# A graph network and a mixture of experts on one core: GpSimd's order within a step, its row scatters spread over five steps, and the low halves of the expert weights on the vector engine

## The chip, the core and the metric

The kernel runs on one core of a Trainium2 chip. A core has engines that each take their own list of instructions in order and wait for one another through semaphores: PE (matmul), DVE (vector), ACT (activations, copies), POOL (GpSimd) and SP (which only issues DMAs here). The metric is device microseconds of one execution; three runs of the kernel before took 917.93, 919.96 and 920.1 us, median 919.96 us.

## The reference

`x` is 16 graphs of 512 nodes with 128 features, `adj` a 512x512 0/1 matrix for each graph. First comes a five-layer gated graph network on the normalised `x`, then a top-2 mixture of 16 experts on the normalised sum. Cut to what is computed:

```python
A = (adj != 0)
h = layernorm(x)
for l in range(5):
    agg = einsum('bij,bid->bjd', A, h @ weight[l])
    r, z = sigmoid(agg @ w_ih_rz.T + h @ w_hh_rz.T + b)
    n = tanh(agg @ w_ih_n.T + b_in + r * (h @ w_hh_n.T + b_hn))
    h = (1 - z) * n + z * h
x = x + h * nodemask
y = layernorm(x)
logits = y @ gate_w + gate_b; top 2 of 16; softmax of the two
moe = sum_k w_k * (relu(y @ w1[e_k] + b1[e_k]) @ w2[e_k] + b2[e_k])
out = x + layernorm(y + moe) * gamma + beta
```

## The kernel before, in words

Products are made to full float32 accuracy from two halves: every operand is kept as a high half (rounded by a copy on ACT) and a low half (value minus high half), and three matmuls take the place of one (`mm3`).

**The graph network** takes the 16 graphs in G = 8 groups of S = 2. A group is ST = 10 steps; step k works on graph k % 2 and layer k // 2, so that while one graph's gates are computed on ACT and DVE, PE is at the other graph. The ten steps are written out for the first group, stand in a hardware loop for groups 1 to 6 (`groups`, L305: one body, run six times, five branches back), and are written out again for the last group. In PE's step the fused products of step k come first (they need `agg_lo`, the low half of the aggregate, from DVE, L1012), then the aggregation for step k+1 (L603, L606), then `hidden_gates` for step k+1 (L576 to L578: nine matmuls, 2.1 us), the first of which needs `h_lo`, the low half of the state, from POOL (`low_part`, L473). DVE's step is a chain: `t_sb` (L1164, needs r from ACT), the low half of the transposed state (L1174 or L1008), `t_sb` again (L1179), `d_sb` (L1184, needs n from ACT), `agg_lo` (L1012), `d_sb` (L1189), `h` (L1192), with extra work in between by a table. At steps 0 and 9 the extra work is `post_x1` (L1020), which adds the result of a graph to x.

**The work that rides along.** While group g is computed, the mixture's routing of group g-1 is: normalise, gate, choose two experts, find each row's place, and scatter the rows into a table in HBM, by 8 indirect DMAs (4 chunks x 2 choices) a graph that POOL issues (`send_rows`, L489). POOL's step before is, in this order: powers for the norms (`rstd_of`, L466, in steps 1, 2 and 8), in step 9 a wait until all rows of the group before have landed (`sent`), `low_part` of the state two steps on, then the scatters, by a table `SEND`: four each in steps 4, 5, 6 and 7.

**The first group** also prepares the expert weights: eight pieces of 128x1024 (`LOADS`) are loaded through two buffers, ACT copies the high half (in its step k, at the end), POOL subtracts to get the low half (`split_lo`, L498) in step k after `low_part`; `experts_split` tells SP that the buffer is free for the piece after next.

**The mixture** follows for the last 300 us (tiles of sorted rows, two matmul layers, scatter back, final norm); the change leaves its code as it is.

Of the kernel before, what the change touches and what calls it, by code (L numbers as in the profile page):

```python
# [16 lines left out]
FP32 = mybir.dt.float32  # L17
# [4 lines left out]
ALU = mybir.AluOpType  # L22
# [7 lines left out]
def build(nc, x, adj, nodemask, weight, w_ih, w_hh, b_ih, b_hh, gate_w, gate_b, w1, b1, w2, b2, gamma, beta, out):  # L30
    B, N, D = x.shape
    L = weight.shape[0]
    E, _, F = w1.shape
    K = 2
    C = N // P
    FC = F // P
    T = B * N
    S = 2
    G = B // S
    ST = S * L  # L40
# [11 lines left out]
    LOADS = 8  # L52

    dispatched = nc.dram_tensor("dispatched", [E * REGION + P, ROW], FP32, kind="Internal").ap()
# [3 lines left out]
    with ctx:  # L58
        def sb(name, shape, dt=FP32):
            return ctx.enter_context(nc.sbuf_tensor(name, shape, dt))  # L60

        def sem(name):
            return ctx.enter_context(nc.semaphore(name))
# [49 lines left out]
        payload = [sb(f"payload{s}", [P, C, K, ROW]) for s in range(S)]  # L113
# [11 lines left out]
        slots = [sb(f"slots{s}", [P, C * K], U32) for s in range(S)]  # L125
# [67 lines left out]
        expert_hi_ready = sem("expert_hi_ready")  # L193
        experts_split = sem("experts_split")
# [22 lines left out]
        row_sent = [sem(f"row_sent{s}") for s in range(S)]  # L217
# [15 lines left out]
        def post_index(g, s):  # L233
            return g * S + s
# [22 lines left out]
        POST_NORM, PREP_NORM = {1: 0, 2: 1}, {3: 0, 9: 1}  # L257
        POST_T, POST_GATE, POST_COUNT = {2: 0, 3: 1}, {3: 0, 4: 1}, {4: 0, 6: 1}
        POST_COPY, POST_WEIGHT = {2: 0, 3: 1}, {4: 0, 6: 1}
        SEND = {4: (0, 0), 5: (0, 1), 6: (1, 0), 7: (1, 1)}  # L260
        assert S == 2 and ST == 10
        CONSTS = 16
        ROUTE_STARTS = (0, 2, 5, 8)
# [7 lines left out]
                       5: ["logits 1"], 6: ["chosen 1"], 7: ["places 1", "slots 1", "ends"],  # L271
                       8: ["map 0"], 9: ["map 1"], 10: ["map 2", "map 3"], 11: ["map"]}
        LAST_NORM, LAST_COPY, LAST_WEIGHT = 1, {0: 0, 4: 1}, {3: 0, 7: 1}
        LAST_SEND = {2: (0, 0), 4: (0, 1), 7: (1, 0), 9: (1, 1)}
        assert LATE_MAP < SLOTS

        def w_piece(i):
# [6 lines left out]
        def before(g, k, first, last):  # L284


            if k == 0 and first:
                return None
            return g * ST + (k - 1), (k - 1) % S, (g if k else g - 1), (k - 1) % ST >= ST - S, not (last and k > 0)

        def expert_parts(i):

            half = i % (LOADS // 2)
            if i < LOADS // 2:
                return w1_hi[:, half * 1024:(half + 1) * 1024], w1_lo[:, half * 1024:(half + 1) * 1024]
            return tuple(w2_parts[:, half * 8:half * 8 + 8, part, :] for part in range(2))

        def raw_piece(i):
            return raw[i % 2] if i < LOADS // 2 else raw[i % 2].rearrange("p (a d) -> p a d", d=D)
# [136 lines left out]
        def _(pool):  # L436
# [26 lines left out]
            def rstd_of(i, summed, norm, powered, ready):  # L463

                pool.wait_ge(summed, i + 1)
                pool.tensor_tensor(norm[:, :, 1], norm[:, :, 1], exponent[:, :], ALU.pow).then_inc(powered, 1)  # L466
                pool.wait_ge(powered, i + 1)
                pool.tensor_tensor(norm[:, :, 0], norm[:, :, 0], norm[:, :, 1], ALU.mult).then_inc(ready, 1)

            def low_part(s, i):  # L470

                pool.wait_ge(h_hi_ready, i + 1)
                pool.tensor_tensor(h_lo[s], h[s][:, :], h_hi[s].bitcast(FP32), ALU.subtract).then_inc(h_lo_ready, 1)  # L473

            def rstd1_of(g, s):
                rstd_of(post_index(g, s), norm1_ready, norm1[s], power1_ready, rstd1_ready)

            def rstd2_of(g, s):
                rstd_of(post_index(g, s), norm2_ready, norm2[s], power2_ready, rstd2_ready)

            def send_rows(g, s, half):

                i = post_index(g, s)
                pool.wait_ge(consts_set, 4)
                pool.wait_ge(slots_ready, i + 1)
                pool.wait_ge(gate_weight_ready, i + 1)
                for c in range(half * C // 2, (half + 1) * C // 2):
                    for k in range(K):
                        pool.indirect_dma_start(  # L489
                            out=dispatched[:, :],  # L490
                            out_offset=bass.IndirectOffsetOnAxis(ap=slots[s][:, c * K + k:c * K + k + 1], axis=0),
                            in_=payload[s][:, c, k, :], in_offset=None).then_inc(row_sent[s], 16)

            def split_lo(i):

                hi, lo = expert_parts(i)
                pool.wait_ge(expert_hi_ready, i + 1)
                pool.tensor_tensor(lo, raw_piece(i), hi.bitcast(FP32), ALU.subtract).then_inc(experts_split, 1)  # L498

            def step(g, k, first, last):  # L500
                if not first and k in POST_RSTD:
                    rstd2_of(g - 1, POST_RSTD[k])
                if not last and k in PREP_RSTD:
                    rstd1_of(g + 1, PREP_RSTD[k])
                if not last and not first and k == ST - 1:
                    sent(g)
                if not (last and k >= ST - S):
                    low_part(k % S, g * ST + k + S)
                if not first and k in SEND:
                    send_rows(g - 1, *SEND[k])  # L510
                if first and k < LOADS:
                    split_lo(k)
                if first and k == LOADS:
                    pool.wait_ge(loaded_bias, 32)
                    pool.tensor_copy(bias_hi[:, :], bias_raw[:, :]).then_inc(bias_split_hi, 1)
                    pool.wait_ge(bias_split_hi, 1)
                    pool.tensor_tensor(bias_raw[:, :], bias_raw[:, :], bias_hi[:, :].bitcast(FP32), ALU.subtract).then_inc(bias_split, 1)

            def sent(g):

                for s in range(S):
                    pool.wait_ge(row_sent[s], g * C * K * 16)
# [21 lines left out]
            def send_results(p, static, turn):  # L544
# [6 lines left out]
                for j in range(2):  # L551
                    pool.indirect_dma_start(  # L552
                        out=result[:, :], out_offset=bass.IndirectOffsetOnAxis(ap=slot[u][:, j, D + 1:D + 2].bitcast(U32), axis=0),
                        in_=res[u][:, j, :], in_offset=None, bounds_check=K * T - 1, oob_is_err=False).then_inc(res_sent[u], 16)
                if static in LAST_SEND:
                    send_rows(G - 1, *LAST_SEND[static])

# [411 lines left out]
        def _(dve):  # L969
            v = dve  # L970
# [185 lines left out]

            PARTS = ("logits", "chosen", "places", "slots")

            def step(g, k, first, last):
                st = g * ST + k  # L1160
                s = k % S
                halves_of = [slice(i * N // 2, (i + 1) * N // 2) for i in range(2)]
                v.wait_ge(r_ready, st + 1)
                v.scalar_tensor_tensor(t_sb[:, :], ps_hn[:, :], cols[:, 5:6], r_sb[:, :], ALU.add, ALU.mult).then_inc(rh_done, 1)  # L1164
                if first and k == 1:
                    v.wait_ge(loaded_x, 16)
                    v.wait_ge(loaded_consts, 64)
                    v.wait_ge(consts_set, CONSTS)
                previous = before(g, k, first, last)
                if previous:  # L1170
                    pst, ps, pg, last_layer, followed = previous
                    if not last_layer:
                        v.wait_ge(ht_hi_ready, pst + 3)
                        v.tensor_tensor(ht_lo[ps], ps_t[:, :].rearrange("p (c d) -> p c d", c=C), ht_hi[ps].bitcast(FP32), ALU.subtract).then_inc(ht_lo_ready, 1)  # L1174
                    elif followed:
                        prepared(pg + 1, ps, pst + 2)
                v.wait_ge(in_done, st + 1)
                v.wait_ge(rh_done, st + 1)
                v.tensor_tensor(t_sb[:, :], ps_in[:, :], t_sb[:, :], ALU.add).then_inc(pre_n_ready, 1)  # L1179
                extras(g, k, "a", first, last)  # L1180

                for i, half in enumerate(halves_of):
                    v.wait_ge(n_ready, st * 2 + i + 1)
                    v.tensor_tensor(d_sb[:, half], h[s][:, half], n_sb[:, half], ALU.subtract).then_inc(d_ready, 1)  # L1184
                if not (last and k == ST - 1):
                    split_agg(st + 1)
                for i, half in enumerate(halves_of):
                    v.wait_ge(d_ready, st * 2 + i + 1)
                    v.tensor_tensor(d_sb[:, half], d_sb[:, half], z_sb[:, half], ALU.mult).then_inc(zd_ready, 1)  # L1189
                for i, half in enumerate(halves_of):  # L1190
                    v.wait_ge(zd_ready, st * 2 + i + 1)
                    v.tensor_tensor(h[s][:, half], n_sb[:, half], d_sb[:, half], ALU.add).then_inc(h_ready, 1)  # L1192
                extras(g, k, "b", first, last)

            v.wait_ge(loaded_x0, 16)
# [120 lines left out]
```

## Time and profile before

| | |
|---|---|
| runs (us) | 917.93, 919.96, 920.1; median 919.96 |
| profiled execution | span 918.1 us from its first to its last instruction; no time of its own stands beside it |
| busy | PE 828.7 us (90%), DVE 745.5 (81%), ACT 547.3 (60%), POOL 521.7 (57%) |
| groups 1 to 6 | some 73.5 us a round |
| chain that ended last | PE 28%, issue 24%, POOL 21%, DVE 18% of the span |

The chain is followed back from the last instruction to what released each step; "issue" in it is time in which an engine waited for nothing that the profile shows. A wait counts for the run's time only where it is in the way of the engine that sets the pace, so the tables of waits are read for one stretch and one engine at a time.

### The profile page before, as it was taken

The numbers are of one execution on the slowest core, as the hardware profiler recorded it, in microseconds if no ns is written. First come the engines' busy times: TensorE is split into PE (matmuls) and PEld (weight loads), VectorE is DVE, ScalarE is ACT, GpSimd is POOL, SyncE is SP. The second block draws the span as 40 slices with busy tenths as digits, with TensorE's granted clock in tenths as the row PEclk, the third lists the DMA queues.
The fourth block names the chain that finished last, engine by engine and source line by source line (L and its number), as shares of the span: only waits on it lengthen the run. The fifth ranks groups of instructions, "written<-read, shape, count | busy, mean of one in ns | idle before, by whom it ended". The sixth has DMA issues, their size and how long they took to land.

```text
span 918.1 us, 17888 instructions
## 1 busy us (share of the span) xinstructions
PE 828.7 (90%) x4642; PEld 675.5 (74%) x4643; DVE 745.5 (81%) x2437; ACT 547.3 (60%) x1096; POOL 521.7 (57%) x570
## 2 busy tenths in 40 slices
PE   6988999899999999999989999949979999995873
PEld 4666887687777778778768778739879999995331
DVE  5889989789799888978978988976865777774697
ACT  5665776585675676667567667535443455454584
POOL 3355328335535634823832742662878888887596
PEclk9999999999999999999999999979998999998897
DMA  9424101300300200210220100012334333320773
GB/s 294 116 70 149 58 1 37 104 0 26 113 0 20 89 30 12 81 47 3 70 67 0 35 12 1 30 43 69 91 102 115 101 100 101 91 72 24 219 224 105
DMA packets 77199, 67.09 MB, mean 73 GB/s; under 512 B 8833, under 2 KB 63021, under 8 KB 77132
## 3 DMA queue, kind: packets, MB, share of 16 engines
q1 hardware_dynamic: 68272, 49.39, 18.5%
q0 software_dynamic: 8704, 16.93, 5.2%
q14 instruction: 49, 0.40, 0.1%
q8 instruction: 18, 0.29, 0.1%
q10 hardware_dynamic: 156, 0.07, 0.0%
HBM read 44.07 MB, written 23.28 MB: 73 GB/s over the span
## 4 chain that ended last, share of the span: by engine, by line
PE 28%; issue 24%; POOL 21%; DVE 18%; ACT 3%; SPq 3%; DMA 2%; DVEq 0%; POOLq 0%; ACTq 0%
POOL dispatched L489 11%; POOL halves L473 6%; PE bank L797 4%; DVE d_sb L1184 3%; PE bank L576 3%; PE bank L759 2%; PE bank L578 2%; PE bank L577 2%; DVE t_sb L1179 2%; PE bank L747 2%; POOL norm L466 2%; SPq L362 2%; DVE norm L1290 2%; POOL result L552 2%; PE bank L749 1%
## 5 line engine op out<-in xcount | busy, mean ns | idle before, releaser
L473 POOL TENSOR_TENSOR halves<-h,halves 128x512 fp32r<-128x512 f32 x80 | 103.4, 1292 | 256.4 <-ACT halves L821 255.7
L489 POOL DMA_INDIRECT dispatched<-payload,slots x128 | 137.1, 1071 | 35.1 <-issue 35.1
L873 ACT ACTIVATE r_sb<-bank,bias_rz 128x512 f32<-128x512 f32 x80 | 54.8, 685 | 141.4 <-PE bank L578 141.4
L929 ACT ACTIVATE adj_raw<-bank 128x512 f32<-128x512 f32 x72 | 43.0, 598 | 107.7 <-PE bank L750 107.7
L576 PE MATMUL bank<-halves,w_hh_hi 128*128 128x512 f32 x240 | 95.6, 398 | 9.5 <-POOL halves L473 9.5
L821 ACT ACTIVATE halves<-bank 128x256 fp32r<-128x256 f32 (+1 forms) x188 | 93.0, 515 | 11.1 <-PE bank L769 8.8
L578 PE MATMUL bank<-halves,w_hh_hi 128*128 128x512 f32 x240 | 95.0, 396 | 0.0
L577 PE MATMUL bank<-halves,w_hh_lo 128*128 128x512 f32 x240 | 94.8, 395 | 0.0
L603 PE MATMUL bank<-edges_all,halves 128*128 128x512 f32 x320 | 89.9, 403 | 0.0
L606 PE MATMUL bank<-edges_all,halves 128*128 128x512 f32 x320 | 87.2, 394 | 0.4 <-DVE halves L1174 0.4
L889 ACT ACTIVATE n_sb<-t_sb,cols 128x256 f32<-128x256 f32 x160 | 72.6, 502 | 22.9 <-DVE t_sb L1179 20.3
L1164 DVE SCALAR_TENSOR_TENSOR t_sb<-bank,cols,r_sb 128x512 f32<-128x512 f32 x80 | 59.8, 747 | 29.9 <-ACT r_sb L873 29.5
L821 ACT ACTIVATE agg_hi<-bank 128x512 fp32r<-128x512 f32 x116 | 69.1, 595 | 21.9 <-PE bank L606 18.8
L576 PE MATMUL bank<-agg_lo,w_fused_hi 128*128 128x512 f32 x160 | 65.4, 408 | 16.7 <-DVE agg_lo L1012 16.7
L1184 DVE TENSOR_TENSOR d_sb<-h,n_sb 128x256 f32<-128x256 f32 x160 | 75.5, 509 | 4.9 <-ACT n_sb L889 4.2
L466 POOL TENSOR_TENSOR norm<-norm,exponent 128x4 f32<-128x4 f32 x48 | 56.0, 1168 | 40.2 <-DVE norm L989 28.7
L606 PEld LDWEIGHTS bank<-edges_all,halves 128*128 128x128 f32 x320 | 59.5, 188 | 16.0 <-DVE halves L1174 2.9
L1012 DVE TENSOR_TENSOR agg_lo<-bank,agg_hi 128x512 fp32r<-128x512 f32 x80 | 54.9, 687 | 17.6 <-ACT agg_hi L821 16.9
L603 PEld LDWEIGHTS bank<-edges_all,halves 128*128 128x128 f32 x320 | 58.4, 189 | 12.0
L577 PE MATMUL bank<-agg_hi,w_fused_lo 128*128 128x512 f32 x160 | 63.5, 397 | 0.0
L578 PE MATMUL bank<-agg_hi,w_fused_hi 128*128 128x512 f32 x160 | 63.5, 397 | 0.0
L576 PEld LDWEIGHTS bank<-halves,w_hh_hi 128*128 128x128 f32 x240 | 45.1, 188 | 23.1 <-POOL halves L473 12.2
(218 smaller groups left out, 2449.4 us busy)
## 6 DMA issues: line engine op xcount, KB each, us to landing
adj_raw<-in_adj SPq DMA_DIRECT2D x16, 1024.0 KB, 5.2
edges_all<-result SPq DMA_DIRECT2D x32, 256.0 KB, 3.1
adj_raw<-dispatched SPq DMA_DIRECT2D x120, 65.0 KB, 1.9
payload<-in_L_ffn_w SPq DMA_DIRECT2D x8, 512.0 KB, 3.6
out_x<-adj_raw SPq DMA_DIRECT2D x16, 256.0 KB, 2.2
dispatched<-payload,slots POOLq DMA_INDIRECT x128
h<-dispatched SPq DMA_DIRECT2D x24, 65.0 KB
dispatched<-pad SPq DMA_DIRECT2D x17, 65.0 KB
```

What stands on the lines that cost most here:

```text
L466: pool.tensor_tensor(norm[:, :, 1], norm[:, :, 1], exponent[:, :], ALU.pow).then_inc(powered, 1)
L473: pool.tensor_tensor(h_lo[s], h[s][:, :], h_hi[s].bitcast(FP32), ALU.subtract).then_inc(h_lo_ready, 1)
L489: pool.indirect_dma_start(out=dispatched[:, :], out_offset=bass.IndirectOffsetOnAxis(ap=slots[s][:, c * K + k:c * K + k + 1], axis=0), in_ ...
L576: pe.matmul(ps, lhsT=w_hi, rhs=v_lo, start=start, stop=False)
L577: pe.matmul(ps, lhsT=w_lo, rhs=v_hi, start=False, stop=False)
L578: return pe.matmul(ps, lhsT=w_hi, rhs=v_hi, start=False, stop=stop)
L603: pe.matmul(ps_agg[:, :], lhsT=ht_hi[s][:, c, :], rhs=edges[s][:, c, :], start=(c == 0), stop=False)
L606: last = pe.matmul(ps_agg[:, :], lhsT=ht_lo[s][:, c, :], rhs=edges[s][:, c, :], start=False, stop=(c == C - 1))
L821: return act.activation(o, i, ACT.Copy)
L889: act.activation(n_sb[:, half], t_sb[:, half], ACT.Tanh, bias=cols[:, 2:3]).then_inc(n_ready, 1)
L1164: v.scalar_tensor_tensor(t_sb[:, :], ps_hn[:, :], cols[:, 5:6], r_sb[:, :], ALU.add, ALU.mult).then_inc(rh_done, 1)
L1184: v.tensor_tensor(d_sb[:, half], h[s][:, half], n_sb[:, half], ALU.subtract).then_inc(d_ready, 1)
```

## The change

Three things. (1) In POOL's step `low_part` now comes ahead of the scatters and of the wait for landed rows (`sent`), which goes to the end of step 9; it still stands behind the powers. (2) In groups 1 to 6 the sixteen scatters go out over five steps: three in steps 4 and 5, four in step 6, two in step 7, four in step 8. The last group keeps four each in steps 4 to 7 (`SEND_SOON`), and the scatters of the mixture's stage keep their places. (3) In the first group the low halves of the expert weights are made by DVE, at the end of its step k, instead of POOL.

```diff
-        SEND = {4: (0, 0), 5: (0, 1), 6: (1, 0), 7: (1, 1)}
+        SEND = {4: [(0, (0, 1, 2))], 5: [(0, (3, 4, 5))], 6: [(0, (6, 7)), (1, (0, 1))],
+                7: [(1, (2, 3))], 8: [(1, (4, 5, 6, 7))]}
+        SEND_SOON = {4: [(0, range(4))], 5: [(0, range(4, 8))], 6: [(1, range(4))], 7: [(1, range(4, 8))]}
...
-            def split_lo(i):
-
-                hi, lo = expert_parts(i)
-                pool.wait_ge(expert_hi_ready, i + 1)
-                pool.tensor_tensor(lo, raw_piece(i), hi.bitcast(FP32), ALU.subtract).then_inc(experts_split, 1)
...
                 if not last and k in PREP_RSTD:
                     rstd1_of(g + 1, PREP_RSTD[k])
+                if not (last and k >= ST - S):
+                    low_part(k % S, g * ST + k + S)
+                if not first:
+                    for s, n in (SEND_SOON if last else SEND).get(k, []):
+                        send_rows(g - 1, s, n)
                 if not last and not first and k == ST - 1:
                     sent(g)
-                if not (last and k >= ST - S):
-                    low_part(k % S, g * ST + k + S)
-                if not first and k in SEND:
-                    send_rows(g - 1, *SEND[k])
-                if first and k < LOADS:
-                    split_lo(k)
...
+            def split_expert(i):
+
+                hi, lo = expert_parts(i)
+                v.wait_ge(expert_hi_ready, i + 1)
+                v.tensor_tensor(lo, raw_piece(i), hi.bitcast(FP32), ALU.subtract).then_inc(experts_split, 1)
...
                     v.wait_ge(zd_ready, st * 2 + i + 1)
                     v.tensor_tensor(h[s][:, half], n_sb[:, half], d_sb[:, half], ALU.add).then_inc(h_ready, 1)
+                if first and k < LOADS:
+                    split_expert(k)
                 extras(g, k, "b", first, last)
```

POOL in the loop of groups 1 to 6, from step 7's scatters to the branch back, before (`halves` is the low half, `norm<-norm,exponent` the power, `dispatched` a scatter):

```order
L489 DMA dispatched<-payload,slots 133248x130 [waits gate_weight_ready,slots_ready,consts_set]
L489 DMA dispatched<-payload,slots 133248x130 x3
L465 REGISTER_ALU
L466 TENSOR_TENSOR norm<-norm,exponent 128x4 [waits norm1_ready]
L468 TENSOR_TENSOR norm<-norm 128x4 [waits power1_ready]
L472 REGISTER_ALU
L473 TENSOR_TENSOR halves<-h,halves 128x512 [waits h_hi_ready]
L522 ISA
L472 REGISTER_ALU [waits row_sent1,row_sent0]
L473 TENSOR_TENSOR halves<-h,halves 128x512 [waits h_hi_ready]
L305 REGISTER_ALU
L305 COMPARE_BRANCH
```

The same stretch after:

```order
L490 DMA dispatched<-payload,slots 133248x130 [waits gate_weight_ready,slots_ready,consts_set]
L490 DMA dispatched<-payload,slots 133248x130
L467 REGISTER_ALU
L468 TENSOR_TENSOR norm<-norm,exponent 128x4 [waits norm1_ready]
L470 TENSOR_TENSOR norm<-norm 128x4 [waits power1_ready]
L475 TENSOR_TENSOR halves<-h,halves 128x512 [waits h_hi_ready]
L490 DMA dispatched<-payload,slots 133248x130 [waits gate_weight_ready,slots_ready,consts_set]
L490 DMA dispatched<-payload,slots 133248x130 x3
L475 TENSOR_TENSOR halves<-h,halves 128x512 [waits h_hi_ready]
L516 ISA
L307 REGISTER_ALU [waits row_sent1,row_sent0]
L307 COMPARE_BRANCH
```

Two scatters instead of four stand ahead of step 8's low half, four stand behind it, and the wait for landed rows stands at the branch instead of ahead of step 9's low half.

DVE in the first group, from step 0's `d_sb` to step 1's second `t_sb`, before:

```order
L1184 TENSOR_TENSOR d_sb<-h,n_sb 128x256 [waits n_ready] x2
L1012 TENSOR_TENSOR agg_lo<-bank,agg_hi 128x512 [waits agg_hi_ready]
L1189 TENSOR_TENSOR d_sb<-d_sb,z_sb 128x256 [waits d_ready] x2
L1192 TENSOR_TENSOR h<-n_sb,d_sb 128x256 [waits zd_ready] x2
L1164 SCALAR_TENSOR_TENSOR t_sb<-bank,cols,r_sb 128x512 [waits r_ready]
L1174 TENSOR_TENSOR halves<-bank,halves 128x512 [waits consts_set,ht_hi_ready,loaded_consts,loaded_x]
L1179 TENSOR_TENSOR t_sb<-bank,t_sb 128x512 [waits rh_done,in_done]
```

And after:

```order
L1184 TENSOR_TENSOR d_sb<-h,n_sb 128x256 [waits n_ready] x2
L1006 TENSOR_TENSOR agg_lo<-bank,agg_hi 128x512 [waits agg_hi_ready]
L1189 TENSOR_TENSOR d_sb<-d_sb,z_sb 128x256 [waits d_ready] x2
L1192 TENSOR_TENSOR h<-n_sb,d_sb 128x256 [waits zd_ready] x2
L1157 TENSOR_TENSOR w_lo<-payload,w_hi 128x1024 [waits expert_hi_ready]
L1164 SCALAR_TENSOR_TENSOR t_sb<-bank,cols,r_sb 128x512 [waits r_ready]
L1174 TENSOR_TENSOR halves<-bank,halves 128x512 [waits consts_set,ht_hi_ready,loaded_consts,loaded_x]
L1179 TENSOR_TENSOR t_sb<-bank,t_sb 128x512 [waits rh_done,in_done]
```

One row more a step, eight in all, and all of DVE's later code stands eight instructions further on.

DVE where its loop of groups 1 to 6 begins, before (a wait on a semaphore alone, between L1008 and L1179, is not printed):

```order
L305 ISA
L1164 SCALAR_TENSOR_TENSOR t_sb<-bank,cols,r_sb 128x512 [waits r_ready]
L1007 REGISTER_ALU
L1008 TENSOR_TENSOR halves<-xn,halves 128x512 [waits ht_hi_ready]
L1179 TENSOR_TENSOR t_sb<-bank,t_sb 128x512 [waits rh_done,in_done]
L1017 ISA
L1020 ISA [waits t_done]
L1020 ISA
L1020 SCALAR_TENSOR_TENSOR x<-bank,cols,x 128x128
```

After, the same rows stand there under shifted line numbers, eight instructions further from the program's start; L305 is the target of the branch back, and the first L1020 is the eighth instruction of the body, with the wait that is not printed counted.

## Rows read from the trace of the kernel before

**Rows 1.** The page: span; instruction DMA queue (packets, MB, share of 16 engines).
```profile
span 918.1 us, 17888 instructions
...
q14 instruction: 49, 0.40, 0.1%
```
**Rows 2.** Waits of PE, first group (us in total, times, longest).
```profile
PE bank L576 <- DVE agg_lo L1012: 8.3, 8, 1.6
```
**Rows 3.** Waits of PE, groups 1 to 7.
```profile
PE bank L576 <- POOL halves L473: 9.5, 6, 1.6
PE bank L576 <- DVE agg_lo L1012: 8.4, 5, 1.8
```
**Rows 4.** Timeline of POOL, end of group 2 (start us, duration us, instruction, idle before).
```profile
239.31 0.98 POOL L489 DMA_INDIRECT dispatched<-payload,slots  x1 [0.30 <-issue]
240.31 1.04 POOL L466 TENSOR_TENSOR norm<-norm,exponent 128x4 f32<-128x4 f32 x1
...
241.77 1.26 POOL L473 TENSOR_TENSOR halves<-h,halves 128x512 fp32r<-128x512 f32 x1
```
**Rows 5.** Timeline of PE, the same stretch.
```profile
240.43 1.08 PE L606 MATMUL bank<-edges_all,halves 128*128 128x512 f32 x4
243.08 0.50 PE L576 MATMUL bank<-halves,w_hh_hi 128*128 128x512 f32 x1 [1.57 <-POOL halves L473]
...
253.95 0.50 PE L576 MATMUL bank<-agg_lo,w_fused_hi 128*128 128x512 f32 x1 [1.56 <-DVE agg_lo L1012]
```
**Rows 6.** Timeline of ACT, the same stretch.
```profile
239.11 0.59 ACT L821 ACTIVATE halves<-bank 128x512 fp32r<-128x512 f32 x1
...
246.19 0.69 ACT L873 ACTIVATE r_sb<-bank,bias_rz 128x512 f32<-128x512 f32 x1 [2.51 <-PE bank L578]
```
**Rows 7.** Line 305, 242 to 247.5: durations in ns, first and last start.
```profile
L305 ACTq COMPARE_BRANCH  x1: 45/45/45, 242.4 to 242.4; - x1
L305 ACTq FUSED_REGOPS  x1: 50/50/50, 242.6 to 242.6; - x1
...
L305 DVEq COMPARE_BRANCH  x1: 63/63/63, 243.8 to 243.8; - x1
L305 DVEq FUSED_REGOPS  x1: 63/63/63, 246.6 to 246.6; - x1
```
**Rows 8.** Chain that ended last, after that branch (start us, us, what).
```profile
247.79 0.07 DVEq L1017
...
251.26 0.09 DVEq L1020
```
**Rows 9.** Instruction queue: from 244 to 254.5 us; from 244 to 318 us, one round.
```profile
q14 instruction: 3, 0.02, 0.7%
...
q14 instruction: 5, 0.04, 0.2%
```
**Rows 10.** Timeline of DVE, group 3's first step, after the branch back.
```profile
251.50 1.12 DVE L1020 SCALAR_TENSOR_TENSOR x<-bank,cols,x 128x128 f32 x4 [2.60 <-issue]
```
**Rows 11.** Timeline of DVE, group 1's first step, reached without a branch back.
```profile
102.33 1.12 DVE L1020 SCALAR_TENSOR_TENSOR x<-bank,cols,x 128x128 f32 x4
103.37 0.75 DVE L1184 TENSOR_TENSOR d_sb<-h,n_sb 128x256 f32<-128x256 f32 x2
```
**Rows 12.** Timeline of all engines, a step of the first group.
```profile
47.69 2.99 DVE L1184 TENSOR_TENSOR d_sb<-h,n_sb 128x256 f32<-128x256 f32 x2 [0.58 <-ACT n_sb L889]
47.81 2.58 POOL L498 TENSOR_TENSOR w_lo<-payload,w_hi 128x1024 fp32r<-128x1024 f32 x1
...
48.20 0.60 ACT L821 ACTIVATE agg_hi<-bank 128x512 fp32r<-128x512 f32 x1
...
51.34 0.50 PE L576 MATMUL bank<-agg_lo,w_fused_hi 128*128 128x512 f32 x1 [1.07 <-DVE agg_lo L1012]
...
53.06 0.75 DVE L1164 SCALAR_TENSOR_TENSOR t_sb<-bank,cols,r_sb 128x512 f32<-128x512 f32 x1 [0.44 <-ACT r_sb L873]
```
**Rows 13.** Groups by form: busy us, mean ns of one.
```profile
L1272 DVE TENSOR_TENSOR adj_raw<-adj_raw,gamma_sb 128x512 f32<-128x512 f32 x16 | 10.9, 680 | 2.0 <-ACT adj_raw L842 2.0
```

More of the change, by code:

```diff
@@ L273, in build @@
         LAST_NORM, LAST_COPY, LAST_WEIGHT = 1, {0: 0, 4: 1}, {3: 0, 7: 1}
-        LAST_SEND = {2: (0, 0), 4: (0, 1), 7: (1, 0), 9: (1, 1)}
+        LAST_SEND = {2: (0, range(4)), 4: (0, range(4, 8)), 7: (1, range(4)), 9: (1, range(4, 8))}
         assert LATE_MAP < SLOTS
@@ L479, in rstd2_of, with send_rows @@
                 rstd_of(post_index(g, s), norm2_ready, norm2[s], power2_ready, rstd2_ready)
-            def send_rows(g, s, half):
+            def send_rows(g, s, copies):
                 i = post_index(g, s)
@@ L486, in send_rows @@
                 pool.wait_ge(gate_weight_ready, i + 1)
[L487 to L492, printed above, removed]
-            def split_lo(i):
-                hi, lo = expert_parts(i)
-                pool.wait_ge(expert_hi_ready, i + 1)
-                pool.tensor_tensor(lo, raw_piece(i), hi.bitcast(FP32), ALU.subtract).then_inc(experts_split, 1)
+                for n in copies:
+                    pool.indirect_dma_start(
+                        out=dispatched[:, :],
+                        out_offset=bass.IndirectOffsetOnAxis(ap=slots[s][:, n:n + 1], axis=0),
+                        in_=payload[s][:, n // K, n % K, :], in_offset=None).then_inc(row_sent[s], 16)
             def step(g, k, first, last):
```

## The prediction

> **What bounds the kernel now.** The table of waits comes first, for PE alone, one stretch at a time. PE is busy nine tenths of the span, so in the graph network a step lasts as long as PE's matmuls, plus what PE waits. In the first group PE waits eight times for `agg_lo` from DVE, 8.3 us in all [rows 2]. In groups 1 to 7 it waits six times for the low half from POOL, 9.5 us, and five times for `agg_lo`, 8.4 us [rows 3]: once a round each. These three sums, 26.2 us, are all that the change can reach; the mixture's 300 us keep their code. The timelines then show each kind once.
>
> Step 8's low half: POOL ends the fourth scatter of step 7 at 240.29, computes a power, and starts the low half at 241.77 [rows 4]. ACT had the high half ready at 239.70 [rows 6]. PE was through with the aggregation at 241.51 and starts the gates at 243.08, 1.57 us late [rows 5]. So POOL's queue, not its data, is late.
>
> The branch back: line 305 shows, engine by engine, the branch and the first instruction of the next round. ACT takes 0.2 us between them, DVE 2.8 us (243.8 to 246.6) [rows 7]. Then DVE stands still again: L1017 at 247.79, the next instruction, L1020, only at 251.26 [rows 8], with nothing in the profile that it waits for [rows 10], and PE gets `agg_lo` 1.56 us late [rows 5]. In that stretch the instruction queue moves three packets, and five in the whole round [rows 9]; a packet of it is 0.40 MB / 49 = 8 KB [rows 1]. In the first round, reached without a branch, L1020 follows without a gap [rows 11]. I read this as code that is fetched: after the branch one piece, and, seven instructions on, the next piece, which the sequencer reaches before it is there. The eighth instruction of the body begins a piece.
>
> The first group: DVE's pair of `d_sb` takes 2.99 us beside POOL's split of 2.58 us [rows 12], and 0.75 us where POOL is quiet [rows 11]. `agg_lo` is queued behind it, and PE waits 1.07 us a step.
>
> **The change part by part.**
>
> *Term A, step 8's low half.* Two scatters fewer stand ahead of it: 2 x 1.28 us (0.98 and the gap of 0.30, [rows 4]). The low half could start 2.5 us earlier, but needs the high half of 239.70: it starts there, ends at 241.0, before PE's 241.51. All six waits go: 9.5 us. The four scatters behind it run from about 241.1 to 246.3; step 9's low half is wanted a step of some 7 us after step 8's, about 247. If DVE's edges work, which falls there, stretches a scatter by a microsecond, it is a little late: I take 0.15 us x 6 = 0.9 us off, between 0 and 0.5 x 6 = 3. The wait for landed rows moves to the branch: the last scatter is issued by 246.3 and lands within a few microseconds; behind that wait in POOL's queue is only the next round's first low half, wanted a step later, about 254. Steps 4 to 7 lose scatters or keep four. The powers stay ahead of the low half; that costs nothing, since step 8's takes 1.46 us up to the low half [rows 4] and now starts 2.56 us earlier, at 237.75, to end at 239.2, still ahead of the high half.
>
> *Term B, the branch back.* What is late next once A's 1.57 us are gone? PE reaches step 0 that much earlier and ACT's r, ready at 246.88 before [rows 6], is ready at 245.3; DVE is back from its branch only at 246.6, a time that hangs on DVE's own branch and not on PE. If DVE's fetches stayed as they are, A would be lost again at five of six rounds. They don't stay: the eight split instructions stand in DVE's list ahead of the loop, and everything behind moves by eight. Seven instructions of the body now stand ahead of the boundary between two pieces; eight later, the whole start of the body, branch target too, lies behind it. The stall at L1020 goes for certain if the reading is right, and the loop touches one piece fewer. Whether the branch itself still fetches depends on how many pieces DVE keeps: ACT's shorter body stays resident, DVE's does not. The five packets of a round are DVE's, since ACT's branch needs none; so before, a round uses five pieces (seven instructions in the first, three more for the rest of the body, one fetched ahead), and after, one fewer. I take it that four fit, because what failed was five. Then five waits of PE go, 8.4 us. From the other side: nothing gained, and of A's 1.57 us only 0.3 a round kept (DVE starts at 246.6 in place of 246.9).
>
> *Term C, the first group.* POOL loses eight splits of 2.5 us, DVE gets them. The trace has no such instruction on DVE; its nearest row is a product of two SBUF tiles of 512 columns at 0.68 us [rows 13], so 1024 columns cost at most twice that, 1.36; the other end is POOL's 2.58 [rows 12]. I take 1.3. Without POOL's split `d_sb` ends 2.24 us earlier, and `agg_lo` waits for ACT's `agg_hi`, done at 48.80 [rows 12]; it ends at 49.5, where PE was free at 51.34 - 1.07 = 50.27. That leaves 0.77 us. The split stands behind `h` and ends about 52.2; the next `t_sb` was at 53.06 [rows 12] and moves up with PE's step to 52.0. It is 0.2 us late, inside the 0.77. Three steps have more in the way (stats before it, or the normalisation on ACT that delays the high half): up to 0.5 us each come back, partly. So C = 8.3 - 0.3 = 8.0 us, between 5 (three quarters of a microsecond late in every other step) and 9.5 (a step also loses the slow first matmul after a wait). The buffers are freed at about the same place in a step, so the loads stay covered.
>
> *Sum.* 9.5 - 0.9 + 8.4 + 8.0 = 25.0 us. On the profiled execution: 918.1 - 25.0 = 893.1 [rows 1]. The median of the runs stands 1.9 us above that span, so I forecast 919.96 - 25.0 = 895.0 us.
>
> **The rivals.**
>
> *M: DVE's branch still misses.* Then DVE is back at 246.6 where r is ready at 245.3; of the 1.3 us a slack like the 0.77 that C finds takes most, PE waits some 0.5 us. One piece of code later, in step 3, the sequencer again reaches a boundary that nothing prefetched, stands 3.4 us (as in rows 8), and what is queued on DVE by then (an estimate of 2.4 us: `agg_lo` at 0.68 and pairs at 0.75) covers all but 1.0 of it. A round gains 1.57 + 1.68 - 0.5 - 1.0 = 1.75 us, times five, plus 1.57 for the round with no branch behind it, less the 0.9, plus C: 17.4 us, 902.5. For it: a DVE body that missed before. Against it: one piece fewer. The Trainium skill, "Runtime: NRT & Kernel Launch", section "Instruction fetch mechanics", says that a taken branch whose target is not in the current 2-page window forces a fetch, with 16 KiB pages; by it this rival would be the forecast, 902.5. The 8 KB packets of rows 1 are not its pages, and ACT's branch in rows 7 fetched nothing.
>
> *S: position plays no part.* The stall at L1020 has another cause and stays behind the branch. Then a round recovers 0.3 us of A at five branches: 1.5 + 1.57 - 0.9 + 8.0 = 10.2, 909.8. For it: the packets are counted, not tied to an engine. Against: rows 11 show the same instruction without a gap.
>
> *Z: no change.* With the split at 1.3 us PE has 0.57 us of its 0.77 left, so each microsecond of split above 1.9 costs PE one a step. At 2.9 us, C is nothing; with S, 1.5 + 1.57 - 0.9 = 2.2 us are left, 917.8. For it: DVE's split reads two SBUF tiles, as `d_sb` does, and POOL's low half of 1.26 us [rows 4] could hold it as the split held `d_sb`. Against: that low half waits for the high half of the state, which ACT makes after r, when the split should be over.
>
> *Slower.* The same, with a split that is as slow on DVE as on POOL: 2.58 us [rows 12] and POOL's 1.26 are 3.84 a step. PE is then 1.9 us late in place of 1.07: eight times 0.87 is 7 us lost; with the 2.2 of S, 4.8 us slower, 924.8. Beyond 0.3% it decides from 2.9 + (2.2 + 2.8)/8 = 3.5 us a split. Against it: the 0.68 us of rows 13, with both inputs in SBUF.
>
> **How the numbers follow.** Forecast (A, B, C) 0.58; M 0.18; S 0.12; Z 0.05; slower 0.07. The forecast's own range goes from 892.6 (C at 9.5, nothing off A) to 900.1 (C at 5, 3 off A). The range for eight in ten reaches up to 909, over M (whose own spread is as wide) and to the edge of S, and down to 889, since steps shorten by a little more than the recorded waits where each wait also slows the matmul behind it. About 0.3%, 2.8 us, is what runs of this kernel can tell from no change. So faster 0.88 (the first three), the same 0.05 (Z), slower 0.07.
>
> **What the profile will show.** A right: no wait of PE for `halves` in step 8; step 8's low half starts on ACT's signal. B right: line 305 shows 0.2 to 0.3 us on DVE between branch and first instruction, no gap at L1020's successor, and PE's five waits for `agg_lo` gone; M: 2.8 us still there and a gap of some 3 us in step 3. C right: steps of 6.7 to 6.9 us in the first group, `d_sb` at 0.75, the split at 1.2 to 1.4 us. It is wrong if a round of groups 2 to 6 still takes 73 us, or the first group's steps stay above 7.5.

## The result, and the profile after

The changed kernel takes 885.44 us (median of 4 runs, 884.33 to 886.03) against 919.54 us before (917.93 to 920.1; the three runs known at the start and one more): a ratio of 0.9629, 95% interval 0.9605 to 0.9652. That is 34.1 us less, where 25.0 were forecast; the forecast was 895.0 us, and its range ended at 889, so the change gained more than the 26.2 us that the prediction held possible. The profiled executions differ by 34.6 us before rounding. The page of the kernel after, rows that answer to [rows 1]:

```profile
span 883.4 us, 17900 instructions
...
PE 820.6 (93%) x4642; PEld 677.0 (77%) x4643; DVE 738.2 (84%) x2445; ACT 546.1 (62%) x1096; POOL 502.1 (57%) x562
...
q14 instruction: 24, 0.20, 0.1%
```

The instruction queue moves 25 packets fewer, five for each of five rounds: DVE's branch back fetches nothing any more.

The waits of PE after, first group (us in total, times, longest), where [rows 2] had 8.3 us for `agg_lo`:

```profile
PE bank L600 <- DVE halves L1174: 1.1, 3, 0.5
```

From 98 to 565 us the same view has no row at all, where [rows 3] had 17.9 us.

**Step 8's low half** ([rows 4 to 6] before). POOL's timeline after, end of group 2 (start us, duration us, instruction, idle before):

```profile
223.60 0.36 POOL L470 TENSOR_TENSOR norm<-norm 128x4 f32<-128x4 f32 x1
224.22 1.30 POOL L475 TENSOR_TENSOR halves<-h,halves 128x512 fp32r<-128x512 f32 x1 [0.27 <-ACT halves L815]
225.69 1.09 POOL L490 DMA_INDIRECT dispatched<-payload,slots  x1 [0.17 <-issue]
...
229.80 0.96 POOL L490 DMA_INDIRECT dispatched<-payload,slots  x1 [0.30 <-issue]
231.25 1.30 POOL L475 TENSOR_TENSOR halves<-h,halves 128x512 fp32r<-128x512 f32 x1 [0.49 <-ACT halves L815]
```

PE's timeline in the same stretch:

```profile
224.88 1.09 PE L600 MATMUL bank<-edges_all,halves 128*128 128x512 f32 x4
225.81 0.39 PE L570 MATMUL bank<-halves,w_hh_hi 128*128 128x512 f32 x1
226.04 0.39 PE L571 MATMUL bank<-halves,w_hh_lo 128*128 128x512 f32 x1
```

Both low halves start on ACT's signal, step 9's too, with four scatters ahead of it. PE goes from the aggregation to the gates without a gap.

**The branch back** ([rows 7, 8, 10] before). Line 307 after is line 305 before; DVE's part of it, around 228 us:

```profile
L307 DVEq COMPARE_BRANCH  x1: 67/67/67, 228.1 to 228.1; - x1
L307 DVEq FUSED_REGOPS  x1: 63/63/63, 228.4 to 228.4; - x1
```

DVE's timeline behind it, with L1014 in the place of L1020:

```profile
229.53 0.75 DVE L1164 SCALAR_TENSOR_TENSOR t_sb<-bank,cols,r_sb 128x512 f32<-128x512 f32 x1 [0.26 <-ACT r_sb L867]
230.23 0.69 DVE L1002 TENSOR_TENSOR halves<-xn,halves 128x512 fp32r<-128x512 f32 x1
230.83 0.69 DVE L1179 TENSOR_TENSOR t_sb<-bank,t_sb 128x512 f32<-128x512 f32 x1
231.44 0.86 DVE L1014 SCALAR_TENSOR_TENSOR x<-bank,cols,x 128x128 f32 x3
```

0.3 us in place of 2.8 at the branch, and no gap ahead of L1014.

**The first group** ([rows 12] before). A step of all engines after:

```profile
56.08 1.22 DVE L1157 TENSOR_TENSOR w_parts<-payload,w_parts 128x1024 fp32r<-128x1024 f32 x1
...
57.22 0.75 DVE L1164 SCALAR_TENSOR_TENSOR t_sb<-bank,cols,r_sb 128x512 f32<-128x512 f32 x1
...
57.88 0.68 DVE L1174 TENSOR_TENSOR halves<-bank,halves 128x512 fp32r<-128x512 f32 x1
...
58.71 1.12 PE L600 MATMUL bank<-edges_all,halves 128*128 128x512 f32 x4
...
59.73 0.83 DVE L1184 TENSOR_TENSOR d_sb<-h,n_sb 128x256 f32<-128x256 f32 x2 [0.58 <-ACT n_sb L883]
...
60.62 0.69 DVE L1006 TENSOR_TENSOR agg_lo<-bank,agg_hi 128x512 fp32r<-128x512 f32 x1
...
61.77 0.40 PE L570 MATMUL bank<-agg_lo,w_fused_hi 128*128 128x512 f32 x1
```

The split takes 1.22 us, the pair of `d_sb` 0.83 in place of 2.99, and PE waits for neither `halves` nor `agg_lo`.

**Where the 34.6 us lie.** ACT computes `r_sb` once a step. The distance between its starts is the length of a step, and the difference between the two traces at the 80 starts says where time was won:

| stretch | forecast | measured |
|---|---|---|
| the first group (C) | 8.0 | 9.65 |
| step 9 of groups 1 to 6, 8.9 to 7.05 us (A) | 9.5 - 0.9 | 11.1 (1.83 to 1.87 each) |
| steps 0 to 4 behind the five branches back (B) | 8.4 | 12.1 (3.68, then 2.05 to 2.16 each) |
| before the first step, elsewhere in the graph network | 0 | 0.6 |
| from the last step to the end | 0 | 1.2 |

The last row belongs to no part: in fourteen traces of these kernels that stretch lasts 313.3 to 315.5 us, and the kernel before's happens to be the longest.

### The profile page after: what moved, and what is told of

Same layout as the page of the kernel before. It is cut to its first block, busy times and chain, and to the rows that moved or that the text cites. A ratio compares the mean times of both kernels' runs of the same rounds, so it can differ in the third digit from the quotient of the medians.

```text
span 883.4 us, 17900 instructions
## 1 busy us (share of the span) xinstructions
PE 820.6 (93%) x4642; PEld 677.0 (77%) x4643; DVE 738.2 (84%) x2445; ACT 546.1 (62%) x1096; POOL 502.1 (57%) x562
## 4 chain that ended last, share of the span: by engine, by line
PE 72%; DVE 11%; issue 7%; POOL 4%; SPq 3%; ACT 1%; DMA 1%; POOLq 0%; ACTq 0%; DVEq 0%
PE bank L570 9%; PE bank L572 9%; PE bank L571 9%; PE bank L600 8%; PE bank L597 7%; PE bank L791 4%; PE bank L617 4%; PE bank L753 3%; PE bank L672 2%; PE bank L659 2%; PE bank L673 2%; PE bank L741 2%; POOL dispatched L490 2%; SPq L364 2%; POOL result L546 2%
## 5 line engine op out<-in xcount | busy, mean ns | idle before, releaser
L490 POOL DMA_INDIRECT dispatched<-payload,slots x128 | 130.9, 1023 | 34.2 <-issue 33.7
L468 POOL TENSOR_TENSOR norm<-norm,exponent 128x4 f32<-128x4 f32 x48 | 62.7, 1305 | 43.3 <-DVE norm L983 31.6
L1184 DVE TENSOR_TENSOR d_sb<-h,n_sb 128x256 f32<-128x256 f32 x160 | 61.5, 421 | 4.1 <-ACT n_sb L883 3.5
L1192 DVE TENSOR_TENSOR h<-n_sb,d_sb 128x256 f32<-128x256 f32 x160 | 60.6, 421 | 0.0
```

Source lines behind the costliest of these rows:

```text
L490: pool.indirect_dma_start(out=dispatched[:, :], out_offset=bass.IndirectOffsetOnAxis(ap=slots[s][:, n:n + 1], axis=0), in_=payload[s][:, n ...
```

## The experiments

Two theories stood against each other. **Position**: the three terms are separate, and B comes from eight instructions that move DVE's loop over the boundary of a piece of code. **Order**: POOL's new order removes the stall, and position plays no part. The first four runs do one part each. The runs come from several chips, on which the kernel before took 917.11 to 919.54 us (each ratio is to the kernel before on the same chip), so a microsecond or two between two of them says little.

**Part three alone** (split on DVE; POOL's order and scatters as before):

```diff
-                if first and k < LOADS:
-                    split_lo(k)
...
+                if first and k < LOADS:
+                    split_expert(k)
```

> The kernel before with the third part of the change alone: the expert weights' low halves on DVE, POOL's order and scatters as before. Position theory (the eight instructions ahead of DVE's loop move its start over the boundary of a piece of code): the first group gives back 9.6 us and the five branches back some 2.05 us each, 10.2 us, while POOL's six waits stay: 919.5 - 19.8 = 899.7 us, the instruction queue at about 24 packets in place of 49. Rival (POOL's order, not position, took the stall away): the first group alone, 909.9 us, 49 packets, the gap ahead of L1020 still there. Rival (waits hide one another: with the branch stall gone POOL's late low half costs more): above 902 us.

897.63 us against 917.58, ratio 0.9775 (0.974 to 0.981); 24 packets, and 2 us under the position theory's 899.7. The instruction queue and 20 us say position. Its waits of PE in groups 1 to 7 are POOL's alone:

```profile
PE bank L568 <- POOL halves L473: 9.5, 6, 1.6
```

**Parts one and two alone** (the changed kernel, with the split back on POOL; calls only):

```diff
+                if first and k < LOADS:
+                    split_lo(k)
...
-                if first and k < LOADS:
-                    split_expert(k)
```

> The changed kernel with the split back on POOL: parts one and two alone, DVE's list as before. Position theory: the six waits of PE for POOL's low half go, but at five branches DVE is back at the same time as before, so of 1.85 us a round only some 0.3 us are kept; with 1.85 us for the round with no branch behind it, 3.4 us: 916.1 us, 49 packets. Rival (the three terms simply add): 11.1 us, 908.4 us, 49 packets. Rival (POOL's order took the stall at L1020 away too): 919.5 - 11.1 - 10.2 = 898.2 us, 24 packets.

926.17 us, ratio 1.0079 (1.005 to 1.0108): slower than before, which none of the three expected; 49 packets. Waits of PE in groups 1 to 7:

```profile
PE bank L578 <- DVE agg_lo L1014: 13.5, 5, 3.1
PE bank L608 <- DVE halves L1010: 5.8, 5, 1.2
```

POOL's wait is gone, and DVE's grew from 8.4 to 19.3 us. DVE and POOL behind the same branch as in [rows 7]; first DVE's timeline:

```profile
246.96 0.75 DVE L1166 SCALAR_TENSOR_TENSOR t_sb<-bank,cols,r_sb 128x512 f32<-128x512 f32 x1 [1.94 <-issue]
247.63 1.20 DVE L1010 TENSOR_TENSOR halves<-xn,halves 128x512 fp32r<-128x512 f32 x1
248.74 0.68 DVE L1181 TENSOR_TENSOR t_sb<-bank,t_sb 128x512 f32<-128x512 f32 x1
252.39 1.12 DVE L1022 SCALAR_TENSOR_TENSOR x<-bank,cols,x 128x128 f32 x4 [2.97 <-issue]
```

and POOL's:

```profile
245.55 0.96 POOL L490 DMA_INDIRECT dispatched<-payload,slots  x1 [0.30 <-issue]
247.00 1.28 POOL L475 TENSOR_TENSOR halves<-h,halves 128x512 fp32r<-128x512 f32 x1 [0.49 <-ACT halves L823]
```

PE is 1.6 us earlier than in the kernel before at this place, DVE is back from its branch at the same time (246.8 against 246.6 of [rows 7]), its low half takes 1.20 us beside POOL's (0.69 in the changed kernel, at 230.23), and the second stall ends 0.9 us later than in [rows 10]. Steps 0 to 4 of a round lose 2.3 to 4.3 us, more than step 9's 1.85 won. Four scatters now run beside the fetch as well; what of the 0.9 us is theirs, and what the slower low half's, was not separated.

Much of the 8.6 us lost is the clock. PE's two waits of this round, 1.16 and 2.67 us, are followed by a stretch at 1.2 GHz (PE busy, PEld, DVE, ACT, POOL, granted clock, DMA share, GB/s):

```profile
256.00:258.00 2.00, 2.00 (x8) 1.68 (x8) 1.69 (x8) 1.41 (x3) 0.00 (x0) 0.50 0.00 0
```

In the kernel before the granted clock is 1.00 there. From the first fused product behind the wait to the next aggregation PE takes 4.22 us (254.84 to 259.06), and 2.77 in the kernel before (253.95 to 256.72). The clock falls behind all five branches here, and behind the first alone in the kernel before: at that one steps 0 to 4 lose 2.3 us, at the other four 3.4 to 4.3. By these rows the clock costs 1.45 us at each of four branches, 5.8 us in all (an estimate).

**Position alone.** Nothing but spare instructions, issued where DVE waits for its first load; n is 8 or 6, on the kernel before:

```diff
+            for i in range(n):
+                v.memset(spare[:, i:i + 1], 0.0)
             v.wait_ge(loaded_x0, 16)
```

> The kernel before with eight clears of a spare column on DVE ahead of its first work, where DVE waits for the first load; nothing else differs. Position theory: DVE's loop starts one instruction behind the boundary of a piece, so five branches give 2.05 us each: 919.5 - 10.2 = 909.3 us, 24 packets. Rival (position plays no part): 919.5 us, 49 packets.

905.67 us, ratio 0.9865 (0.983 to 0.9901); 24 packets, and 3.6 us less than the position theory's 909.3. Eight clears of a spare column make the kernel 12 us faster, and only POOL's wait is left in groups 1 to 7 (9.6 us, 6 times). The step starts gain 2.1 us behind four branches and 3.7 behind the first, as in the changed kernel.

> As the run with eight clears, with six: one instruction of the loop's body stays ahead of the boundary of the piece. Position theory with five pieces where four fit: nothing is gained, 919.5 us within 1.5, 49 packets, the gap standing at the second instruction of the body. Rival (distance from the program's start matters in proportion, or any clear ahead helps): between 908 and 913 us. Rival (position plays no part): 919.5 us, but then the run with eight says so too.

932.56 us, ratio 1.0144 (1.0106 to 1.0182): 15 us slower, with 49 packets. No theory had it. Position holds (six do not do what eight do), but the price was wrong. Line 306 (305 before) and then DVE's timeline:

```profile
L306 DVEq COMPARE_BRANCH  x1: 63/63/63, 246.3 to 246.3; - x1
L306 DVEq FUSED_REGOPS  x1: 63/63/63, 249.1 to 249.1; - x1
```

```profile
253.81 0.75 DVE L1165 SCALAR_TENSOR_TENSOR t_sb<-bank,cols,r_sb 128x512 f32<-128x512 f32 x1 [6.32 <-issue]
```

The seven instructions that stood ahead of the boundary held the step's two `t_sb` and its low half, which is what PE and ACT need first; the second fetch then ran beside PE's gates. With one instruction ahead of the boundary both fetches, 2.8 and 4.7 us, come before any of that work, and PE waits 17.0 us for the low half in five rounds. The clock falls behind four of these five waits as well (0.50 from 256 to 258 us).

**Parts one and two with eight clears:** the run with parts one and two alone, and n = 8.

> Parts one and two (POOL's order and scatters) with the split left on POOL, and eight clears of a spare column on DVE ahead of its first work. Position theory: parts one and two lost time alone only because the branch stall took their 1.85 us a round and then grew; with the loop's start behind the boundary they give all six steps: 905.7 - 11.1 = 894.6 us, which is the changed kernel plus the 9.65 us of its first group, 24 packets, no wait of PE for POOL's low half. Rival (parts one and two cost 8.6 us by themselves, through scatters beside the adjacency's load): 905.7 + 8.6 = 914.3 us.

894.29 us, ratio 0.9738 (0.9702 to 0.9773), 25 packets, no wait of PE in groups 1 to 7: the same two parts that lose 8.6 us at the old position win 11.4 us over the clears alone (two chips; by the step starts 11.1). All steps of groups 1 to 7 are as long as in the changed kernel within 0.1 us; the 9.6 us that its trace is behind where group 1 starts lie in the first group.

**How many pieces are kept.** The changed kernel with n = 60 and n = 100:

> As the run with a hundred clears, with sixty: the loop's start 61 behind a boundary, 67 ahead of the next, its 309 instructions in three pieces. Theory that four pieces are kept, one of them fetched ahead: nothing is fetched at a branch, 885.4 us within 1.5, 24 packets or one more. Rival (any other place than right behind a boundary costs fetches): 49 packets and 890 us or more.

886.19 us, ratio 0.965 (0.9614 to 0.9685), 25 packets: no fetch at a branch.

> The changed kernel with a hundred clears ahead of DVE's first work, which issue in 2.9 us where DVE waits 3.4 us for the first load. The loop's start then stands 101 instructions behind a boundary, 27 ahead of the next, and its 309 instructions lie in four pieces, with one fetched ahead five. Theory that four pieces are kept: every branch fetches again, 49 packets, 2.7 us at the branch and some 3.4 us behind the 27th instruction: at least 10 us more than the changed kernel, 895 us or more. Rival (only a boundary within the first few instructions hurts, residence plays no part): 885.4 us within 1.5, 24 packets.

893.11 us, ratio 0.9728 (0.9692 to 0.9764), 50 packets. The loop, in four pieces if a piece holds 128 instructions (an estimate, explained further down), is fetched again each round; line 308 (305 before), and PE's wait in groups 1 to 7:

```profile
L308 DVEq COMPARE_BRANCH  x1: 63/63/63, 230.1 to 230.1; - x1
L308 DVEq FUSED_REGOPS  x1: 63/63/63, 233.1 to 233.1; - x1
```

```profile
PE bank L601 <- DVE halves L1003: 5.8, 5, 1.2
```

So, by that estimate, three pieces and the one fetched ahead stay, four and one do not. The price, 7.7 us, is less than the 10 expected: with 27 instructions ahead of the next boundary that piece is there in time, and only the branch's own 3.0 us count, 1.7 us a round.

**The moved wait.** The changed kernel with `sent(g)` back ahead of the low half:

```diff
+                if not last and not first and k == ST - 1:
+                    sent(g)
                 if not (last and k >= ST - S):
                     low_part(k % S, g * ST + k + S)
...
-                if not last and not first and k == ST - 1:
-                    sent(g)
```

> The changed kernel with the wait for landed rows put back ahead of step 9's low half, where the kernel before has it; the scatters stay spread over five steps. In the trace of the changed kernel the packets of step 8's last scatter run at 234.5 to 235.5 us, 4.7 us after its issue, and PE wants step 9's low half at 232.7. Theory (moving the wait is what lets four scatters stand in step 8): the low half ends at about 237.0, 4.3 us late in each of six rounds: 885.4 + 26 = 911 us. Rival (the landing is hidden, or the low half has slack enough): 885.4 us within 1.5.

920.59 us, ratio 1.0013 (0.9989 to 1.0037): the whole gain is lost, 35 us in place of the 26 expected. POOL's timeline, and PE's waits in groups 1 to 6:

```profile
235.90 0.96 POOL L490 DMA_INDIRECT dispatched<-payload,slots  x1 [0.30 <-issue]
242.15 1.26 POOL L475 TENSOR_TENSOR halves<-h,halves 128x512 fp32r<-128x512 f32 x1 [5.29 <-DMA dispatched<-payload,slots]
```

```profile
PE bank L570 <- POOL halves L475: 24.0, 6, 5.4
```

POOL waits 5.29 us behind the last scatter's issue (it ends at 236.86) for the rows to land, beside the adjacency's load. A wait of PE of 4.0 us on average costs 5.9 us of a step, in part since the clock falls behind it; stretches of the same kernel, PE's wait of 4.48 us ending at 243.46 (PE busy, PEld, DVE, ACT, POOL, granted clock, DMA share, GB/s):

```profile
241.00:245.00 4.00, 1.54 (x4) 1.25 (x5) 1.47 (x7) 0.00 (x0) 1.26 (x1) 0.78 0.03 10
245.00:249.00 4.00, 4.00 (x18) 3.21 (x17) 0.27 (x1) 0.99 (x2) 0.00 (x0) 0.79 0.00 0
```

**The spreading.** The changed kernel with four scatters each in steps 4 to 7:

```diff
-                    for s, n in (SEND_SOON if last else SEND).get(k, []):
+                    for s, n in SEND_SOON.get(k, []):
```

> The changed kernel with the scatters back in four steps, four each in steps 4 to 7, as before; the wait for landed rows stays at the branch and the split on DVE. Theory (it is the spreading alone that frees step 8's low half; the order of low half and scatters within a step does not): four scatters of step 7 stand ahead of it again, PE waits six times 1.57 us, each worth 1.85 us of step: 885.4 + 11.1 = 896.5 us. Rival (the moved wait and the order did it): 885.4 us within 1.5.

896.69 us, ratio 0.9785 (0.9764 to 0.9806), with PE's six waits for POOL back (9.5 us). A is the spreading, and the moved wait is what allows it. That the low half stands ahead of step 8's own four scatters was not tried apart.

**Two splits in place of one:**

```diff
+                v.tensor_tensor(lo, raw_piece(i), hi.bitcast(FP32), ALU.subtract).then_inc(split_once, 1)
+                v.wait_ge(split_once, i + 1)
                 v.tensor_tensor(lo, raw_piece(i), hi.bitcast(FP32), ALU.subtract).then_inc(experts_split, 1)
```

> The changed kernel with each of the eight splits of the first group computed twice on DVE, so 1.25 us more a step. Reading by the trace after: in a step of the first group the low half that DVE gives to the aggregation (halves) ends at 58.56 and PE takes it at 58.71, 0.15 us of slack, and agg_lo ends 0.46 us ahead of PE; 1.1 us of wait a step and 0.15 to 0.25 us behind each wait make 8 x 1.25 = 10 us: 895 us. Rival (the prediction's working, by which PE has 0.57 us left and agg_lo alone decides): 8 x 0.7 = 5.6 us, 891 us. Rival (DVE has room): 885.4 us.

895.59 us, ratio 0.977 (0.9755 to 0.9785). Timeline of a step of the first group:

```profile
63.30 1.23 DVE L1160 TENSOR_TENSOR w_parts<-payload,w_parts 128x1024 fp32r<-128x1024 f32 x1
...
65.10 0.68 DVE L1177 TENSOR_TENSOR halves<-bank,halves 128x512 fp32r<-128x512 f32 x1
...
65.84 1.20 PE L601 MATMUL bank<-edges_all,halves 128*128 128x512 f32 x4 [0.97 <-DVE halves L1177]
```

PE waits 0.97 us, and for `halves`, not `agg_lo`; steps 4 to 7 are 1.22 to 1.30 us longer. (Step 1 is 4.5 us longer in this trace, with DVE standing 2.5 us where it waits for the constants.) At 2.45 us a split on DVE is worth no more than POOL's 2.5 (894.29 us, the run with parts one and two and eight clears, on another chip).

**A version that goes further.** In the first group's step 1 DVE waits for the constants ahead of a low half that needs none of them; the changed kernel's wait of DVE there:

```profile
DVE halves L1174 <- DMA beta_sb<-in_L_ffn_beta: 0.8, 1, 0.8
```

```diff
-                if first and k == 1:
+                if first and k == 2:
                     v.wait_ge(loaded_x, 16)
```

> The changed kernel with DVE's three waits for the constants and the second half of x in the first group's step 2 in place of step 1, where they stand ahead of a low half that needs none of them. In ten traces of these kernels DVE waits there 0.6 to 2.9 us for the last constant (0.8 in the changed kernel's), and step 1 lasts 7.24 us against 6.48 of the next. Theory: step 1 falls to about 6.5 us, 0.7 us in such an execution and up to 2.1 in others: 884 us, 0.1 to 0.2% under the changed kernel of the same call. Rival (the wait falls on something that step 2 needs as early): no difference.

> The changed kernel itself, so that the run with the later wait is compared on the same chip: 885.4 us within 1.5 by every theory.

884.01 us (882.96 to 885.28) against 887.08 (884.71 to 889.99) for the changed kernel on the same chip, 5 runs each; ratios to the kernel before 0.9643 (0.963 to 0.9657) and 0.9681 (0.966 to 0.9702). The changed kernel itself misses what was expected of it by 0.2 us, its five runs spread over 5.3 us, and they overlap with those of the later wait. In the two traces step 1 falls from 7.40 to 6.48 us. So the step gives 0.9 us and the medians differ by 3.1: a gain is likely, and its size is not settled.

## Why the prediction was wrong, and what of it was right

**The mechanisms.** All three announced signs came: no wait for POOL's low half, 0.3 us at the branch with no gap behind it, and a first group with a split of 1.22 us (1.3 taken) and no wait for `agg_lo`. Its steps missed their sign, by the step that failed below: of steps 1 to 8 five last 6.47 to 6.60 us where 6.7 to 6.9 were announced, the other three 7.06 to 7.47. B's reading was the risky one. The eight and six clears, and the sixty and the hundred, bear it out: the place of the loop's start decides, and four pieces stay (if a piece holds 128 instructions).

The Trainium skill, "Runtime: NRT & Kernel Launch", section "Instruction fetch mechanics", gives most engines 32 KiB for instructions, refilled in blocks of 16 KiB. The total agrees with four pieces, each a packet of 8 KB [rows 1]; the block does not, it is 8 KB in this queue. The same section counts 256 instructions in 16 KiB, so a piece of 8 KB would hold 128: that is an estimate by that page, on which the runs with sixty and a hundred clears were laid out; they agree with it and do not measure it.

**The step that failed** is "These three sums, 26.2 us, are all that the change can reach". The idle time in the table of waits is less than what a wait costs. In [rows 5] the gates follow the aggregation's start by 2.65 us (240.43 to 243.08), after by 0.93 (224.88 to 225.81): 1.72 us, not 1.57, since idle time counts from the modelled end of the matmul before (225.97 after), and a matmul that follows closely starts 0.16 us ahead of that. The first one after a wait also holds PE longer. PE's next row in the kernel before:

```profile
243.42 0.39 PE L577 MATMUL bank<-halves,w_hh_lo 128*128 128x512 f32 x1
```

It comes 0.34 us behind 243.08, where 0.23 is usual (225.81 to 226.04). Together 1.83 us for a wait recorded as 1.57, as step 9 shows: 0.26 us each, 4.9 us for nineteen waits. The prediction named this only for the low end of its range, and gave it 3.6 us there (892.6 to 889). Of the 9.6 us by which the two traces differ more than the forecast, these 4.9 are the largest part. The Trainium skill, "Perfetto Trace Analysis", section "Tensor Engine Instruction (MATMUL, LD_WEIGHTS)", says that a matmul's end in the profile is an estimate; matmuls that start 0.16 us ahead of that end agree with it.

The other terms that were mis-sized, by their size:
- **The first branch's 1.6 us more** than the others. The kernel before has the clock's lower level there. Stretches of the kernel before (PE busy, PEld, DVE, ACT, POOL, granted clock, DMA share, GB/s):

```profile
178.00:180.00 2.00, 0.92 (x4) 0.67 (x4) 2.00 (x7) 0.00 (x0) 0.00 (x0) 1.00 0.00 0
...
180.30:182.00 1.70, 1.70 (x7) 1.39 (x6) 1.70 (x8) 1.33 (x3) 0.00 (x0) 0.50 0.00 0
182.00:183.60 1.60, 1.60 (x5) 1.22 (x5) 1.57 (x9) 0.50 (x2) 1.26 (x1) 0.50 0.00 0
...
185.00:187.00 2.00, 2.00 (x10) 1.63 (x9) 1.31 (x4) 1.64 (x4) 0.36 (x1) 1.00 0.00 0
```

  Behind the stall, with PE busy 0.92 of 2 us, 3.3 us run at 1.2 GHz. With eight clears, which take the stall away, the same steps run at 1.00. The prediction looked at the second branch only, where the granted clock stays at 1.00 (252 to 262 us).
- **The 0.9 us off A** were not needed: step 9's low half starts on ACT's signal (231.25).
- **Step 1 behind a branch** is 0.22 us shorter in each round, 1.1 us; the working stopped at step 0.
- Against these, steps 1 and 3 of the first group gave 0.56 and 0.48 us where the others gave 1.3 to 1.5. Step 1 waits for the constants, step 3 has DVE's and ACT's norm in it, as foreseen; the 0.3 us taken off C for such steps were too few, and the dearer waits of the others cover it.

**C's slack was sought at the wrong reader.** The prediction gave PE 0.77 us at `agg_lo`. The nearer limit is the transposed low half that DVE makes first: it ends at 58.56, 0.15 us ahead of PE. The split of 1.22 us only just fits. The rivals Z and slower took 2.9 and 3.5 us as the split that makes C nothing or worse; by the doubled split it is 2.45.

**The rivals' prices.** S and Z took 0.3 us a round as what is left of A if DVE's stall stays. Parts one and two alone show a loss of 0.4 to 2.5 us a round: a stall whose end hangs on a fetch is not moved by an earlier PE; PE waits longer for it, and the clock falls behind the wait. M, a branch that misses, was priced at 7.5 us over the forecast, and a loop in four pieces costs 7.7; the sum is close by luck, since the stall in step 3 that it counted on does not come.

## What to carry to other kernels

Size a gain by the length of the step, from one start to the same start of the next, and by all rounds; the recorded idle time of a matmul engine is a lower bound (here 1.57 for 1.83 us). Where an engine comes back late from a branch with nothing to wait for, count its instructions to the next boundary of its code pieces: eight idle instructions ahead of the loop were worth 12 us here, six cost 15, and any edit ahead of a loop can do either. Two changes that each look late by themselves may hide behind one another, so run them singly and together: parts one and two lost 8.6 us alone, and won 11.4 where the code was moved as well.

## What was not expected of the hardware

- The place of a loop in the program decides over 27 us of 918: 905.67 us with eight clears ahead of it, 932.56 with six, 917.58 with none.
- A piece fetched at a branch took 2.8 to 3.0 us (246.6 less 243.8 in [rows 7]; 233.1 less 230.1), the piece behind it 3.5 us in [rows 8] and 4.7 with six clears. The load of the adjacency, 1 MB, runs in the same stretch; DMA queues of the kernel before, 243.5 to 253 us:

```profile
q1 hardware_dynamic: 528, 1.05, 34.8%
...
q14 instruction: 3, 0.02, 0.8%
```

  That the load is what makes the second fetch longer was not tried.
- In the run with the early wait POOL waited 5.29 us, until 242.15, for the rows of a scatter issued at 235.90, beside that load.
- Waits of PE of 1.16 and 2.67 us in one step, in the run of parts one and two alone, were followed by a stretch at 1.2 GHz; the single wait of 1.56 us behind the same branch in the kernel before was not.
